# A decoder block on one core: a new order of work in its first stage

### Which function is being tuned?

```python
# 1: mixing, with a sparse 512x512 mask
attn = jnp.einsum('ds,td->st', w1, w2) * sparse_mask
x = x + gelu(jnp.einsum('bds,st->bdt', layernorm(x), attn) + b2)   # exact gelu
# 2: cross attention on ctx, 32 query heads, 8 key/value heads of 128, rotary positions
x = x + xattn(layernorm(x), ctx, ctx, mask, wq, wk, wv, wo)
# 3: gated feed-forward, weights repeated 4 times, plus low-rank terms
x = x + ffn(layernorm(x))
```

### Which lines change?

TensorE transposes batches 0 and 1 between the third and fourth quarter of the weight product, then mixes batches 0 and 1 side by side, quarter by quarter of the mixing weights; from batch 2 on each step is a mix, then a first-block transpose two batches ahead, then a second-block transpose two batches behind (before: three). VectorE's and GpSimd's queues follow the same steps: the mask products, roundings and transposes' subtractions are interleaved, statistics are taken batch by batch, and GpSimd takes one power per batch from the fifth on. Key and query weights are loaded and rounded between the two halves of the context, and the first four chunks are loaded ahead of the last three batches of x. The early tiles go one step forward, and each rotation's addition follows the next step's residual.

```diff
+        STEPS = range(2, B + LAG)
+        turns_a = [(1, b) for b in range(4)]
+        turns_s = [(0, b) for b in range(5)]
+        for b in STEPS:
+            turns_a += [(1, b + 2)] * (b + 2 < B) + [(2, b - 2)] * (b - 2 < B)
+            turns_s += [(1, b - 2)] * (b - 2 < B) + [(0, b + 3)] * (b + 3 < B)
-        early_tiles = {B - 1: [0], B: [1, 2], B + 1: [3, 4], B + 2: [5, 6]}
-        PRE = 4
+        early_tiles = {6: [0], 7: [1], 8: [2, 3], 9: [4], 10: [5, 6]}
+        chunks_by = {1: 2, 2: 3, 3: 4, 4: 5, 5: 6, 6: 8, 7: 10, 8: 13, 9: 16, 10: CH_CTX + CH_EVEN}
+        early_order = ([CH_A + 2 * k for k in range(KC)] + [CH0 + e for e in range(TE)]
+                       + [CH_A + 2 * k + 1 for k in range(KC)])
@@ sync
-            for b in range(4, B):
+            sp.dma_start(xres[:, 4, :], x[4]).then_inc(in_x[4], 16)
+            for c in range(CH_A, CH_A + RING):
+                load_chunk(c)
+            for b in range(5, B):
                 sp.dma_start(xres[:, b, :], x[b]).then_inc(in_x[b], 16)
@@ tensor (before: all four quarters, transpose 0, transpose 1, then the steps)
+            for k in range(KC - 1):
+                weight_product(k)
             pe.wait_ge(in_cst, 16)
             transpose_a(1, 0)
             transpose_a(1, 1)
+            weight_product(KC - 1)
+            for k in range(KC):
+                pe.wait_ge(at_lod, k + 1)
+                for b in range(2):
+                    if k == 0:
+                        pe.wait_ge(tr_lo, place_a[1, b] + 1)
+                    mix(b, k)
+                if 1 <= k <= 2:
+                    transpose_a(1, k + 1)
+            pe.wait_ge(b2_lo, 1)
+            mix_bias(0)
+            mix_bias(1)
+            for b in STEPS:
                 if b < B:
                     pe.wait_ge(tr_lo, place_a[1, b] + 1)
+                    pe.wait_ge(gel, b - 1)
                     for k in range(KC):
+                        mix(b, k)
+                    mix_bias(b)
+                if b + 2 < B:
+                    transpose_a(1, b + 2)
+                if b - 2 < B:
+                    transpose_a(2, b - 2)
                 for t in early_tiles.get(b, []):
                     project(t, None)
@@ scalar
             split_a(1, 0)
             split_a(1, 1)
+            for m in range(KC):
+                split_at(m)
+            split_a(1, 2)
+            for c in early_chunks(1):
                 chunk(c)
+            split_a(1, 3)
+            gelu(0)
+            gelu(1)
+            for b in STEPS:
+                if 4 <= b + 1 < B:
+                    split_a(1, b + 1)
+                if b >= 3:
+                    split_a(2, b - 3)
                 for c in early_chunks(b):
                     chunk(c)
                 if b < B:
+                    gelu(b)
@@ vector
+            split_a(1, 0)
+            dve.wait_ge(in_spm, 16)
+            mask_product(0)
+            split_a(1, 1)
+            mask_product(1)
+            split_at(0)
+            mask_product(2)
+            split_at(1)
+            norm_a(1, 2)
+            mask_product(3)
+            split_at(2)
+            split_at(3)
+            norm_a(1, 3)
             ...
+            split_a(1, 2)
+            dve.wait_ge(in_x[4], 16)
+            norm_stats(0, 4)
+            split_a(1, 3)
+            for b in STEPS:
+                if b + 2 < B:
+                    norm_a(1, b + 2)
+                if 4 <= b + 1 < B:
+                    split_a(1, b + 1)
+                if b - 2 < B:
+                    dve.wait_ge(x1d, b - 1)
+                    norm_stats(1, b - 2)
+                if b >= 3:
+                    split_a(2, b - 3)
                 for t in early_tiles.get(b - 1, [])[:1]:
                     rope(t, None)
+                if b + 3 < B:
+                    dve.wait_ge(in_x[b + 3], 16)
+                    norm_stats(0, b + 3)
+                if b - 2 < B:
+                    norm_a(2, b - 2)
                 for t in early_tiles.get(b - 1, [])[1:]:
                     rope(t, None)
@@ gpsimd
+            inverse_a(0, 0, 2)
+            inverse_a(0, 2, 2)
+            for c in early_chunks(1):
                 chunk(c)
+            inverse_a(0, 4)
+            residual(0)
+            for b in STEPS:
+                if b - 1 < B:
+                    residual(b - 1)
+                if b - 2 < B:
+                    inverse_a(1, b - 2)
+                if b + 3 < B:
+                    inverse_a(0, b + 3)
+                for t in early_tiles.get(b - 1, []):
+                    add_rope(t, None)
                 for c in early_chunks(b):
                     chunk(c)
```

More of the change, by code:

```diff
@@ L273, in chunk_dst @@
                 return hi[:, c // 2], lo[:, c // 2]
+            c = stream_of(c)
             if c < CH0:
@@ L288, in chunk_src @@
             src = stg[:, c % RING, :]
-            if c >= CH0 and place_of(c)[1][0] == "v":
+            if stream_of(c) >= CH0 and place_of(stream_of(c))[1][0] == "v":
                 return src.rearrange("p (k c) -> p k c", k=KC)
@@ L304, in value_count, with powers, stream_of, weights_place @@
             return B * (n // (2 * B)) + (n % B + 1 if n // B % 2 == 0 else B)
-        turns_a = [(1, 0), (1, 1)]
-        for b in range(B + LAG):
-            turns_a += [(1, b + 2)] * (b + 2 < B) + [(2, b - LAG)] * (b >= LAG)
-        place_a = {t: i for i, t in enumerate(turns_a)}
-        early_tiles = {B - 1: [0], B: [1, 2], B + 1: [3, 4], B + 2: [5, 6]}
-        PRE = 4
-        def early_chunks(b):
-            rest, steps = CH0 + CH_EVEN - CH_A - PRE, B + LAG - 1
-            return range(CH_A + PRE + rest * min(b, steps) // steps,
-                         CH_A + PRE + rest * min(b + 1, steps) // steps)
+        STEPS = range(2, B + LAG)
[4 more added lines that the diff above has]
+            turns_s += [(1, b - 2)] * (b - 2 < B) + [(0, b + 3)] * (b + 3 < B)
+        place_a = {t: i for i, t in enumerate(turns_a)}
+        place_s = {t: i for i, t in enumerate(turns_s)}
+        POWS = len(turns_s) - 2
+        def powers(norm, b):
+            i = place_s[norm, b]
+            return i // 2 + 1 if i < 4 else i - 1
+        early_tiles = {6: [0], 7: [1], 8: [2, 3], 9: [4], 10: [5, 6]}
+        chunks_by = {1: 2, 2: 3, 3: 4, 4: 5, 5: 6, 6: 8, 7: 10, 8: 13, 9: 16, 10: CH_CTX + CH_EVEN}
+        def early_chunks(b):
+            return range(CH_A + chunks_by.get(b - 1, 0), CH_A + chunks_by[b])
+        early_order = ([CH_A + 2 * k for k in range(KC)] + [CH0 + e for e in range(TE)]
+                       + [CH_A + 2 * k + 1 for k in range(KC)])
+        def stream_of(c):
+            return early_order[c - CH_A] if CH_A <= c < CH0 + TE else c
+        def weights_place(half, e):
+            if half == 0:
+                return KC + e + 1
+            if half == 1:
+                return CH_CTX + TE
+            return first_chunk(half // 2) + e - CH_A + 1
         UPS = FT * 4
@@ L368, in load_chunk @@
                         sp.wait_ge(chunk_lo, at(c - RING - CH_A + 1, RING, turn))
-                sp.dma_start(stg[:, c % RING, :], stream[c] if src is None else src)\
+                sp.dma_start(stg[:, c % RING, :], stream[stream_of(c)] if src is None else src)\
                   .then_inc(in_stg[c % RING], 16)
@@ L382, in _ @@
             sp.dma_start(spm[:], spmask.rearrange("(m p) t -> p m t", p=P)).then_inc(in_spm, 16)
-            for b in range(4, B):
+            sp.dma_start(xres[:, 4, :], x[4]).then_inc(in_x[4], 16)
+            for c in range(CH_A, CH_A + RING):
+                load_chunk(c)
+            for b in range(5, B):
                 sp.dma_start(xres[:, b, :], x[b]).then_inc(in_x[b], 16)
             sp.dma_start(maskq[:], mask.rearrange("b q k -> q b k")).then_inc(in_mask, 16)
-            for c in range(CH_A, 4 * RING):
+            for c in range(CH_A + RING, 6 * RING):
                 load_chunk(c)
-            with sp.Fori(0, (NCH - 4 * RING) // RING) as turn:
+            with sp.Fori(0, (NCH - 6 * RING) // RING) as turn:
                 for r in range(RING):
-                    place = sp.snap(turn * RING + (4 * RING + r))
-                    load_chunk(4 * RING + r, turn, stream[bass.ds(place, 1)].rearrange("a p n -> (a p) n"))
+                    place = sp.snap(turn * RING + (6 * RING + r))
+                    load_chunk(6 * RING + r, turn, stream[bass.ds(place, 1)].rearrange("a p n -> (a p) n"))
             sp.wait_ge(tile_mm, TE * 2 * KV)
@@ L418, in _, with weight_product @@
         def _(pe):
-            for k in range(KC):
+            def weight_product(k):
                 pe.wait_ge(chunk_hi, 2 * k + 2)
@@ L442, in project @@
                 half, e = t // TE, t % TE
-                g = half // 2
-                pe.wait_ge(chunk_lo, at(first_chunk(g) + e - CH_A + 1, CPT, turn))
+                pe.wait_ge(chunk_lo, at(weights_place(half, e), CPT, turn))
                 if t < 2 * TE and e:
@@ L458, in project, with mix, mix_bias @@
```

(73 more changed lines are left out.)

### What did one profiled run look like?

How to read it: one execution, slowest core, us unless ns; L and a number is a source line. 1 busy time by engine, 2 the same in 40 slices (tenths; PEclk the granted TensorE clock), 3 DMA queues, 4 the chain that set the end, 5 groups by cost and what they waited for, 6 DMA issues and landing times. The chain is left out here.

```text
span 729.0 us, 11789 instructions
## 1 busy us (share of the span) xinstructions
PE 703.2 (96%) x3624; PEld 582.4 (80%) x3624; DVE 502.2 (69%) x1303; ACT 301.1 (41%) x901; POOL 350.5 (48%) x298
## 2 busy tenths in 40 slices
PE   6799999999999999999999999999999999989997
PEld 5577888888888888888888888888888887766674
DVE  5877766666666566667656656666666667999865
ACT  4553234443534342534343434344434436735431
POOL 1688634353546243536453426465343333656532
PEclk9899999999999999999999999999999999999999
DMA  8522111111111010111110001121000006000011
GB/s 298 177 86 88 31 43 29 31 43 31 45 45 43 30 29 29 43 29 44 48 53 15 29 29 43 29 72 43 30 29 16 1 1 197 1 1 1 0 58 58
DMA packets 19630, 35.50 MB, mean 49 GB/s; under 512 B 2635, under 2 KB 3659, under 8 KB 19587
## 3 DMA queue, kind: packets, MB, share of 16 engines
q1 hardware_dynamic: 19587, 35.01, 15.7%
HBM read 32.91 MB, written 2.10 MB: 48 GB/s over the span
## 5 line engine op out<-in xcount | busy, mean ns | idle before, releaser
L1238 POOL TENSOR_TENSOR pr<-pr,rc 128x512 f32<-128x512 f32 x64 | 66.6, 1041 | 294.7 <-DVE rc L1061 294.7
L733 ACT CAST pT_h<-ps 128x512 fp32r<-128x512 f32 x64 | 37.6, 587 | 242.1 <-PE ps L520 242.1
L1002 DVE TENSOR_TENSOR pT_l<-ps,pT_h 128x512 fp32r<-128x512 f32 x64 | 44.2, 691 | 101.5 <-ACT pT_h L733 101.5
L257 PE MATMUL ps<-wo_h,o_h 128*128 128x512 f32 x256 | 105.9, 413 | 2.7 <-DVE o_l L1025 2.5
L1209 POOL TENSOR_TENSOR qr<-qr,rot 128x512 f32<-128x512 f32 x80 | 102.4, 1288 | 10.0 <-DVE rot L951 9.8
L771 ACT ACTIVATE pr<-pr,nmx 128x128 f32<-128x128 f32 x256 | 99.8, 394 | 13.0 <-DVE nmx L1042 13.0
L257 PE MATMUL ps<-xT_h,wq_h 128*128 128x512 f32 x256 | 104.1, 407 | 0.8 <-DVE rot L951 0.7
L259 PE MATMUL ps<-wo_h,o_l 128*128 128x512 f32 x256 | 100.8, 394 | 0.0
L259 PE MATMUL ps<-xT_h,wq_l 128*128 128x512 f32 x256 | 100.2, 391 | 0.0
L258 PE MATMUL ps<-wo_l,o_h 128*128 128x512 f32 x256 | 100.1, 391 | 0.0
L258 PE MATMUL ps<-xT_l,wq_h 128*128 128x512 f32 x256 | 99.7, 389 | 0.0
(11 more groups left out here) (156 smaller groups left out, 1516.6 us busy)
## 6 DMA issues: line engine op xcount, KB each, us to landing
stg<-in_stream SPq DMA_DIRECT2D x96, 256.0 KB, 2.6
xres<-in_x SPq DMA_DIRECT2D x8, 256.0 KB, 6.9
out<-ost SPq DMA_DIRECT2D x8, 256.0 KB, 2.1
spm<-in_spmask SPq DMA_DIRECT2D x1, 1024.0 KB, 8.1
g_raw<-in_w1q SPq DMA_DIRECT2D x1, 688.0 KB, 4.0
g_raw<-in_w3q SPq DMA_DIRECT2D x1, 688.0 KB, 6.9
bg_raw<-in_bg_rows SPq DMA_DIRECT2D x1, 516.0 KB, 8.5
bu_raw<-in_bu_rows SPq DMA_DIRECT2D x1, 516.0 KB, 10.3
```

The lines of the kernel that those rows point to most:

```text
L257: pe.matmul(dst, a_hi, b_hi, start=first, stop=False)
L1002: dve.tensor_tensor(pT_l[:], ps[:, 4, :], f(pT_h[:]), ALU.subtract).then_inc(pT_lod, 1)
L1238: pool.tensor_tensor(pr[:, n % 2], pr[:, n % 2], rc[:, n % 2, :].rearrange("p (h a) -> p h a", a=1) .to_broadcast([P, HG, P]), ALU.mult).t ...
```

### How long did it take before?

| | before |
|---|---|
| median of 3 runs | 731.06 us (728.98 to 731.86) |
| the profiled execution's own time | 731.16 us |
| its span in the profile | 729.0 us |
| TensorE busy | 703.2 us (96%) |
| VectorE busy | 502.2 us (69%) |
| ScalarE busy | 301.1 us (41%) |
| GpSimd busy | 350.5 us (48%) |
| mean granted TensorE clock | 0.995 |
| DMA | 35.50 MB, mean 49 GB/s |

### Did it help?

The kernel now needs 0.6% more time.

The changed kernel is slower: 733.8 us (733.07 to 734.81, 5 runs) against 729.83 us for the kernel before in the same runs, a ratio of 1.006 with a 95% interval of 1.0047 to 1.0073.

The account below looks back on a forecast made before the run. TensorE, busy for 96% of the span, was taken to bound the kernel. Waits and low clock of 3.3, 2.5 and 2.0 us gave 7.8 - 1.5 - 0.9 - 0.5 + 0.6 = 5.5 us won: 725.5 us, range 721.5 to 729.5.

Parts of the forecast that it names:

- the wait before the first mix: First stage: TensorE's 3.3 us wait before the first mixing product shrinks to some 1.5 us, short enough to keep the clock.
- The third batch waits about 0.9 us for the first Gelu: First stage: both first mixes now end together, so the third batch waits about 0.9 us, taken off the gain.
- 0.5 us of new waits: Steps of batches 3 and 4: VectorE's queue holds 4.6 us against TensorE's 4.2, so 0.5 us is taken off.
- The shorter waits of the last tiles: Last tiles: shorter waits on rounded weights and rotations, counted as 0.6 us of gain.
- The strongest way to the other side: Reordered steps: in-order VectorE and GpSimd block each other, nine 1 us waits, clock low, about 735 us; chance of slower 0.05.

### Why was the prediction wrong?

The prediction was 725.5 us, 5.5 us below the kernel before; measured were 733.8 us, about 4 us above it.

- *The transposes ahead of the last weight quarter and the early mask products shorten the wait before the first mix from 3.3 to about 1.5 us, and the clock stays up.* Right, and better than forecast: the wait is 0.6 us, and the granted clock from 20 to 30 us rose from 0.66 to 1.00. Part of this was luck: the mask had landed before VectorE was ready for it, so the first mask product began at 17.48 us and not at the 18.37 that the forecast took over from the kernel before.
- *The third batch waits about 0.9 us for the first Gelu.* It waited 0.6 us. The mix of batch 2 started 6.67 us sooner (27.90 against 34.57 us).
- *VectorE's queue holds about 4.6 us of work against TensorE's 4.2 in the steps of batches 3 and 4, so 0.5 us of new waits.* This step failed. VectorE's period there is 5.62 us, and TensorE waits 1.16, 1.16 and 1.27 us in the steps of batches 3 to 5, then 0.68, 3.81 and 1.08 us before the last three second-block transposes that wait: 9.2 us in all, where 2.0 us were lost before and the prediction counted on 0.5. These 8.7 us too few are about the size of the whole miss (8.3 us). The count of the work was near: with the collisions described below kept out, the period was 4.69 us, 0.44 of it a wait for GpSimd's power. What it left out is that a normalisation takes about 0.95 us longer beside a GpSimd operation; and even without that 3.5 us of these waits remain, 2.8 of them in one wait behind a rotation and a late power.
- *The shorter waits of the last tiles give 0.6 us.* The tiles' waits for rotations (0.9 us before) are gone from the trace, but nothing was won by it, as TensorE now stands longer in the waits ahead of them.
- *The strongest way to the other side: VectorE and GpSimd block each other in the reordered steps, with the clock low, about 735 us.* The time is near what happened (733.8 us), but the steps differ: six waits instead of nine, of 0.68 to 3.81 us, made in the main by a collision and not by the order of the queues, and, in these steps, a lower clock only after the 3.81 us wait: the six matmuls from 67.89 to 70.60 us took 2.71 us, where the six from 71.09 to 72.48 us, at the full clock, took 1.39. I gave a slower kernel 1 chance in 20.

The main cause is a collision between VectorE and GpSimd. The normalisation of 128x512 on VectorE takes 0.55 us alone and 1.48 to 1.65 us when a GpSimd addition or subtraction of 128x512 on SBUF begins within 0.07 us of it. This happened to nine of the sixteen normalisations of the first stage in the changed kernel, and to two in the kernel before. In six of the nine the end of GpSimd's power let both go at once: the new order takes statistics and powers batch by batch, so a normalisation often starts when its power is ready, which is just when GpSimd goes on to its next operation. In the last three it was the end of a rotation on VectorE, which GpSimd adds while VectorE goes on to normalise (timeline of the changed kernel):

```profile
65.51 1.59 DVE L939 TENSOR_SCALAR xn<-xres,mv,rstd 128x512 f32<-128x512 f32 x1
65.56 1.26 POOL L1280 TENSOR_TENSOR qr<-qr,rot 128x512 f32<-128x512 f32 x1 [1.51 <-DVE rot L1020]
```

This line sums the sixteen normalisations of the first stage in the kernel before (by shape: busy us, mean ns):

```profile
L887 DVE TENSOR_SCALAR xn<-xres,mv,rstd 128x512 f32<-128x512 f32 x16 | 12.2, 769 | 0.0
```

in the changed kernel:

```profile
L939 DVE TENSOR_SCALAR xn<-xres,mv,rstd 128x512 f32<-128x512 f32 x16 | 17.7, 1109 | 2.2 <-POOL rstd L1269 2.0
```

and in the changed kernel with one thing added, that in each step GpSimd waits after its last power until VectorE has normalised:

```profile
L939 DVE TENSOR_SCALAR xn<-xres,mv,rstd 128x512 f32<-128x512 f32 x16 | 9.7, 614 | 3.5 <-POOL rstd L1269 3.3
```

With that wait alone the kernel took 727.91 us, 5.9 us less than the changed kernel (its ratio to the kernel before is 0.9983, 0.9973 to 0.9993, against 1.006, so some 5.6 us if the difference between the chips is taken out); VectorE's period fell from 5.62 to 4.69 us and TensorE's waits for normalised rows from 9.2 to 3.5 us. Wait by wait, the 1.16, 1.16 and 1.27 us in the steps of batches 3 to 5 became 0.28, 0.24 and 0.24, the 0.68 and 1.08 went, and the 3.81 became 2.77: each lost 0.7 to 1.1 us, where one collision costs about 0.95. So the collision is shown to be the cause of the loss: with all but one of the nine removed, and every order kept, the change is a small gain.

No change of queue order that was tried won the loss back: putting the normalisation ahead of a rotation, ahead of the statistics, the first with fewer chunks on GpSimd, or all of it together took 733.47, 736.56, 734.9 and 737.57 us, none below the changed kernel by more than its runs scatter. With the rotation moved, VectorE stood before GpSimd's powers instead (9.4 us in place of 2.0).

The Trainium skill, page "SBUF — State Buffer", section "Who interferes with whom", says that VectorE in a two-port mode, which scalar operations like this one on SBUF data can enter, and GpSimd hold one pair of ports exclusively, and that the one that issues second blocks until the first has finished. The trace agrees that one waits for the other: the normalisation at 32.35 us ends at 33.85, 0.29 us after the GpSimd chunk that began at 32.28 and ended at 33.56, and GpSimd's next operation, beside it, takes 1.48 instead of 1.29 us. The recorded starts do not tell which of the two is held up: the normalisation at 58.29 us began 0.05 us ahead of GpSimd's addition (58.34 to 59.61) and still ended 0.29 us after it, at 59.90. The same section of the Trainium skill exempts VectorE operations with at most one SBUF input outside that mode; here too the trace agrees, as a subtraction with one input in PSUM took 0.68 us at 33.77 beside GpSimd's residual.

What stays open: why the change with the collision kept out gains about 1.4 us (729.34 to 727.91), and not the 5.5 forecast, is told by its trace only in part. In its profiled execution the first scores start at 78.49 us, against 82.12 in that of the kernel before, and the spans are 725.4 and 729.0 us, so this pair is 3.6 us apart; but that execution of the kernel before, on another chip, took 731.16 us, 1.8 above the median here. With the collision kept out, 2.8 us of waiting are left in front of the seventh second-block transpose, behind a rotation, and three waits of about 0.25 us. The rotation is not all that this transpose waits for, as GpSimd's power for it ends only at 62.58 us, 0.38 us before its normalisation starts. That the 2.8 us can be had back was not shown: normalising ahead of the rotation and moving chunks forward, together, took 731.72 us, and GpSimd's powers came later.

### What carries over to other kernels?

When two engines share a path to memory, look at what one semaphore lets go on both at once: an operation that gets its last input from GpSimd started here within 0.07 us of GpSimd's next one. Budget such an operation at its collided time (here 1.5 us, not 0.55) unless something keeps them apart, and count the work of the engine that fills the steps, not only of the one that bounds the kernel. Where a slow stretch in front of the steps is taken away, ask which work of other engines was done beside it, since it moves into the steps: here the statistics of three batches, which VectorE took between 26.75 and 32.5 us before and inside the steps after.

### What did the runs show of the hardware?

- A VectorE normalisation of 128x512 in float32 from SBUF to SBUF: 0.55 us alone, 1.48 to 1.51 us when a GpSimd operation of 1.3 us starts 0.06 or 0.07 us before it, 1.59 to 1.65 us when it starts 0.05 to 0.07 us after it. VectorE's statistics (0.68 to 0.69 us) and subtractions from PSUM (0.68 us) did not change beside GpSimd.
- A deliberate wait on GpSimd in eight steps, 0.66 or 0.67 us in six of them and 1.88 and 1.00 us in two, took the changed kernel from 733.8 to 727.91 us.
- In the first 100 us of the changed kernel's profiled execution TensorE's clock fell once: after the 3.81 us wait at 63 us, matmuls started 0.43 us apart (lower level, 1.2 GHz) until 70.6 us and 0.23 us apart (2.4 GHz) from then on. After a 2.77 us wait at nearly the same place, in the profiled execution with the waits on GpSimd, they stayed 0.23 us apart.
